# Splitting edge attributes inside the loop of a graph convolution, with one counting column in four built by VectorE

## The chip, the cores and the metric

The kernel runs on one core of one Trainium2 chip. The metric is the device time of one execution in microseconds (us). Three runs of the kernel before took 733.42 to 735.9 us, median 734.44 us.

## The reference, cut to what matters

Two graph layers over 3125 nodes with 16 features and 103125 edges (`src`, `dst`, sorted by `dst`), each edge with 8 attributes:

```python
h   = silu(edge_attr @ W1 + b1)                       # 64 hidden values for each edge
We  = (h @ W2 + b2).reshape(-1, 16, 16)               # a 16x16 matrix for each edge
msg = einsum('ei,eio->eo', x[src], We)
out = segment_sum(msg, dst) / max(count(dst), 1) + x @ root + bias
x   = layernorm(x + silu(layernorm(out) + x))
x   = layernorm(x + log_softmax(gin(relu(gin(x)))))   # gin: segment_sum(x[src], dst), then two small matmuls
```

## The kernel before

**The loop.** The edges are padded to 51 units of 16 tiles of 128 edges. A unit has four quarters of four tiles; Q counts the quarters, 0 to 203. Engines hand work to one another by semaphores in an order written out by hand, in `merged()` of each engine. In each quarter:

- TensorE (L802): `count_tiles` (L734) multiplies two one-hot like operands of each tile into PSUM, so that counts of (source block, destination slot) become columns of a matrix `adjacency`, which the second layer uses instead of gathering again. One operand, `dense_src` (128x128), is sign(column - source + 0.5), that is -1 or +1; the other, `dense_key` (128x150), is 0 or 1. Then `hidden_now` (L748) makes the hidden values of the next quarter, `outer_sums` (L766) the outer products of x and hidden values for each destination slot, and `gather_tiles` (L717) fetches x[src] for two tiles of the next unit by one-hot matmuls. In the first quarter of a unit `group_values` (L779) applies the second weights W2 to the sums of the unit before; in the second, `unit_values` (L788) folds them. Both stand between `count_tiles` and `hidden_now`.
- ScalarE (L1065): `keep_counts` (L1025) copies the counts out of PSUM, `silu_now` the hidden values, `keep_sums` (L1038) the outer sums, and `signs` (L1049) makes the four `dense_src` tiles of quarter Q+2, one ACTIVATE for each tile. `keep_groups` and `keep_values` copy the results of the W2 step once in a unit. `group_values` writes into PSUM bank 1 beside the counts, so `keep_counts` of a first quarter waits for it; `keep_sums` waits for it as well, since it overwrites `z_sb`. `group_values` waits for `keep_sums` of the last quarter of the unit before.
- VectorE (L1457): `count_hots` (L1294) makes the four `dense_key` tiles. `pick` (L1272) takes the gathered values out of PSUM (a multiply with `mask`, L1286, and a reduction, L1291), once for each half of a unit: `pick(u, 1)` in quarter 1 of unit u, `pick(u + 1, 0)` at the end of quarter 3. `place_x` (L1310) makes the moving operand of `outer_sums`, `source_hots` (L1261) the one-hot weights of the gather two units ahead, `tile_hots` a small one-hot. `gather_tiles` waits for the `pick` that empties its PSUM bank; each `pick` waits for its `gather_tiles`.
- GpSimd (L621) fetches x[src] of eight of the sixteen tiles by indirect DMAs (L628), up to three units ahead. SyncE issues all other DMAs; `load_stack` (L504) brings the split attributes of each half unit.

**The start.** Attributes are used as three bf16 parts whose sum is the f32 value. All of them (3.3 MB, three chunks of 128x2176) are loaded at the start (L480) and split there: ScalarE casts (L1017), VectorE subtracts (L1256, L1259), in turn, five steps for each chunk. SyncE stores the parts to DRAM (L519), from where `load_stack` reads them. In VectorE's order the first chunk stands before `stack_weights`, the other two before `pick(0, 0)`, the first pick of the loop. ScalarE waits for all stored parts before its first `signs`.

**The end.** After the loop come the last W2 step, the sums by node (L836), a guard that looks for overflowing counts, the norms, and the second layer twice (L904 mainly).

Of the kernel before, what the change touches and what calls it, by code (L numbers as in the profile page):

```python
# [6 lines left out]
P = 128  # L7
# [32 lines left out]
EA_CHUNKS = 3  # L40
EA_N = EDGE_N * EDGE_F // P
# [23 lines left out]
BY_SIGN = 4  # L65
# [25 lines left out]
assert GUARDS * GUARD == BLOCKS_C * SLOTS and QUARTER == BY_SIGN and H == 1 << H_BITS and P == 1 << P_BITS and SPLITS * REST <= P and UNIT * TILE_SLOTS == P  # L91
assert max(len(r) for r in REACHED + CONV_REACHED) * P <= LP and EA_N % EA_CHUNKS == 0 and STACKED <= EA_N // EA_CHUNKS


def gnn_kernel(nc, x_rows, x_cols, x_nodes, ids, src_all, dst_all, src_rows, tile_bases, side_bases, conv_bases, conv_offsets, dense_bases,
# [7 lines left out]
    with ctx:  # L103
# [18 lines left out]
        ea_parts = nc.dram_tensor("ea_parts", (SPLITS, EDGE_F, EDGE_N), bf16, kind="Internal").ap()  # L122
# [3 lines left out]
        ea_flat = early("ea_flat", [P, EA_N], f32)  # L126
# [22 lines left out]

        split, split_sb = scope()  # L150
        ea_part = [split_sb(f"ea_part{k}", [P, EA_N], bf16) for k in range(SPLITS)]
        ea_left = [[split_sb(f"ea_left{k}{b}", [P, EA_N // EA_CHUNKS], f32) for b in range(2)] for k in range(2)]
        split.close()
# [59 lines left out]
        sign_bias = sb("sign_bias", [P, TILE_N], f32)  # L213
        tile_key = sb("tile_key", [P, TILE_N], f32)
# [10 lines left out]
        src_l = [conv_sb(f"src_l{s}", [P, ONEHOT * P], f16) for s in range(2)]  # L225
        src_hot = [conv_sb(f"src_hot{s}", [P, WHOLE + 1, ONEHOT * P], bf16) for s in range(2)]
# [44 lines left out]
        one_eps = sb("one_eps", [P, 2], f32)  # L271
        over = sb("over", [GUARDS, GUARD], bf16)
# [9 lines left out]
        groups_ps = bank[:, 1, :].rearrange("p (i n) -> p i n", i=2)[:, :, WIDTH:WIDTH + P // 2]  # L282
        conv_ps = bank[:, 3, WIDTH:WIDTH + F]
# [15 lines left out]
        ea_in = [sem(f"ea_in{k}") for k in range(EA_CHUNKS)]  # L299
# [16 lines left out]
        ea_stored = [sem(f"ea_stored{k}") for k in range(EA_CHUNKS)]  # L316
# [143 lines left out]
        def _(sp):  # L460
# [9 lines left out]
            sp.dma_start(src_rows_sb[:, :], src_rows).then_inc(rows_in, 16)  # L470
            sp.wait_ge(x_row_zeroed, 1)
# [6 lines left out]
            n = EA_N // EA_CHUNKS  # L478
            for k in range(EA_CHUNKS):
                sp.dma_start(ea_flat[:, n * k:n * k + n], edge_attr_flat[:, n * k:n * k + n]).then_inc(ea_in[k], 16)  # L480
# [16 lines left out]
            def feed_units():  # L497
                def load_l(u):
                    s = u % 2
                    if u >= 2:  # L500
                        sp.wait_ge(src_hots, u - 1)
                    sp.dma_start(src_l[s][:, :], l_rows[u:u + 1, BY_DMA * P:].to_broadcast([P, ONEHOT * P])).then_inc(l_in[s], 16)

                def load_stack(g):  # L504
                    s = g % 2
                    if g >= 2:
                        sp.wait_ge(hid_made, 2 * (g - 1))
                    chunks = {(STACKED * g) % EA_N // n, (STACKED * g + STACKED - 1) % EA_N // n}
# [1416 lines left out]
```

## Time and profile before

| | |
|---|---|
| median of three runs | 734.44 us |
| time of the profiled execution | 734.98 us |
| its span in the profile | 733.2 us |
| TensorE busy | 631.6 us (86%), 13127 matmuls |
| ScalarE busy | 563.0 us (77%) |
| VectorE busy | 554.4 us (76%) |
| GpSimd busy | 421.1 us (57%) |
| TensorE's clock in the loop | full (2.4 GHz) |

The span divides into a start (to about 62 us), the loop (62 to 595 us, 51 units) and the rest (138 us). "Busy" is counted from the start to the end of instructions that overlap within an engine; the distance from one start to the next is smaller than an instruction's duration. TensorE's ends are modelled, so that a TensorE shown as 100% busy may still wait a little. The idle time in brackets behind a row is that of the engine just before the instruction.

### The profile page before, as it was taken

How to read it: one execution, taken by the hardware profiler on the slowest of the kernel's cores; microseconds unless marked ns; L12 is line 12 of the kernel's file. 1: busy time of each engine (PE TensorE's matmuls, PEld its weight loads, DVE VectorE, ACT ScalarE, POOL GpSimd, SP SyncE). 2: the span in 40 equal slices, each digit the busy share in tenths (PEclk: the TensorE clock that was granted, in tenths of full speed). 3: DMA queues.
4: the chain of work that ended last, by engine and by line, in shares of the span. 5: the costliest groups of instructions: out<-in, count | busy, mean ns of one | idle time of the engine just before them, and what ended most of it. 6: DMA issues, size and time to landing. Idle time of an engine off the chain costs nothing.

```text
span 733.2 us, 32324 instructions
## 1 busy us (share of the span) xinstructions
PE 631.6 (86%) x13127; PEld 572.4 (78%) x13129; DVE 554.4 (76%) x1801; ACT 563.0 (77%) x1565; POOL 421.1 (57%) x412
## 2 busy tenths in 40 slices
PE   0027999999999999999999999999999986397881
PEld 0027999999999999999999999999999953286880
DVE  5857888888888888888888888888888749853234
ACT  0448999999999999999999999999999950101003
POOL 0885777777777777777777777777777000000000
PEclk9977999999999999999999999999999965598895
DMA  8543233223322322222222222222223130100001
GB/s 273 202 155 89 50 69 63 70 51 67 64 68 52 67 65 68 54 64 67 66 56 63 68 64 56 63 68 65 56 63 68 30 82 3 13 4 3 4 4 13
DMA packets 46368, 47.11 MB, mean 64 GB/s; under 512 B 22194, under 2 KB 29617, under 8 KB 45831
## 3 DMA queue, kind: packets, MB, share of 16 engines
q1 hardware_dynamic: 33159, 41.60, 19.9%
q0 software_dynamic: 13056, 3.37, 5.4%
q8 instruction: 108, 1.77, 1.0%
q14 instruction: 45, 0.37, 0.2%
HBM read 39.17 MB, written 5.74 MB: 61 GB/s over the span
## 4 chain that ended last, share of the span: by engine, by line
PE 83%; DVE 11%; ACT 3%; issue 2%; SPq 1%; DMA 0%; DVEq 0%; ACTq 0%
PE bank L727 31%; PE bank L775 17%; PE bank L744 7%; PE bank L904 7%; PE bank L784 7%; PE bank L762 5%; PE bank L729 3%; DVE conv_to_node L1380 1%; ACT ea_part L1017 1%; PE bank L791 1%; DVE ea_left L1256 1%; PE bank L758 1%; DVE ea_left L1259 1%; PE bank L884 1%; DVE span L1193 1%
## 5 line engine op out<-in xcount | busy, mean ns | idle before, releaser
L628 POOL DMA_INDIRECT x_src<-in_x_rows,src_all_sb x408 | 420.9, 1032 | 148.9 <-issue 140.5
L727 PE MATMUL bank<-table_parts,src_hot 128*128 128x128 bf16 x3672 | 255.9, 222 | 14.8 <-DVE picked L1286 14.2
L1054 ACT ACTIVATE dense_src<-iota_all,sign_bias 128x128 bf16<-128x128 f16 x816 | 263.7, 420 | 1.5 <-issue 1.5
L727 PEld LDWEIGHTS bank<-table_parts,src_hot 128*128 128x128 bf16 x3672 | 218.1, 99 | 28.6 <-issue 15.1
L1300 DVE TENSOR_SCALAR dense_key<-iota_all,tile_key 128x150 bf16<-128x150 f16 x816 | 163.3, 271 | 0.0
L1033 ACT ACTIVATE adjacency<-bank 128x600 fp8e4<-128x600 f32 x204 | 146.2, 716 | 5.9 <-PE bank L744 0.7
L775 PE MATMUL bank<-x_slot,hid_now 64*65 64x64 f32 x3264 | 141.3, 226 | 1.0 <-ACT z_sb L1045 0.9
L1286 DVE TENSOR_TENSOR picked<-bank,mask 128x512 f32<-128x512 f32 x102 | 70.5, 692 | 82.8 <-issue 67.9
L1045 ACT ACTIVATE z_sb<-bank 65x512 f32<-65x512 f32 x204 | 124.9, 612 | 0.9 <-PE bank L775 0.9
L775 PEld LDWEIGHTS bank<-x_slot,hid_now 64*65 64x65 f32 x3264 | 113.3, 136 | 11.8 <-issue 1.3
L744 PE MATMUL bank<-dense_key,dense_src 128*128 128x150 bf16 x816 | 88.1, 229 | 3.0 <-DVE dense_key L1300 2.2
L729 PE MATMUL bank<-table_rest,src_hot 128*128 128x128 bf16 x408 | 90.1, 221 | 0.0
L1268 DVE TENSOR_SCALAR src_hot<-src_l,columns_sb 128x1024 bf16<-128x1024 f16 x204 | 89.3, 481 | 0.0
L1320 DVE TENSOR_TENSOR x_slot<-x_src,hot_near 128x256 f32<-128x256 f32 x204 | 85.4, 418 | 1.8
L1023 ACT ACTIVATE hid_now<-bank 128x256 f32<-128x256 f32 x204 | 80.3, 394 | 0.0
L762 PE MATMUL bank<-w_now,stack 104*128 104x64 bf16 x816 | 58.3, 194 | 22.0 <-DMA stack<-ea_parts 21.4
L1291 DVE TENSOR_REDUCE x_src<-picked 128x64 f32<-128x512 f32 x102 | 70.0, 686 | 3.5
L762 PEld LDWEIGHTS bank<-w_now,stack 104*128 104x128 bf16 x816 | 40.4, 97 | 32.9 <-issue 32.1
L904 PEld LDWEIGHTS bank<-node_parts,adjacency 128*128 128x128 fp8e4 x1950 | 53.2, 97 | 12.0 <-DVE node_parts L1680 7.4
L904 PE MATMUL bank<-node_parts,adjacency 128*128 128x48 bf16 x1950 | 54.6, 186 | 8.7 <-DVE node_parts L1680 5.0
L744 PEld LDWEIGHTS bank<-dense_key,dense_src 128*128 128x128 bf16 x816 | 58.8, 98 | 3.7 <-DVE dense_key L1300 2.5
L1124 ACT ACTIVATE gin_cols<-bank 128x128 f32<-128x128 f32 (+1 forms) x6 | 1.9, 310 | 74.9 <-PE bank L921 74.9
(169 smaller groups left out, 442.6 us busy)
## 6 DMA issues: line engine op xcount, KB each, us to landing
stack<-ea_parts SPq DMA_DIRECT2D x306, 48.0 KB
src_l<-l_rows SPq DMA_DIRECT2D x51, 256.0 KB
x_src<-in_x_rows,src_all_sb POOLq DMA_INDIRECT x408
ea_parts<-ea_part SPq DMA_DIRECT2D x9, 544.0 KB, 2.8
ea_flat<-in_edge_attr_flat SPq DMA_DIRECT2D x3, 1088.0 KB, 10.8
dst_all_sb<-in_dst_all SPq DMA_DIRECT2D x1, 408.0 KB, 3.1
tile_bases_sb<-in_tile_bases SPq DMA_DIRECT2D x1, 408.0 KB, 4.2
src_low<-in_side_bases SPq DMA_DIRECT2D x2, 204.0 KB, 4.6
```

Of the source, the lines that this page charges most:

```text
L628: pool.indirect_dma_start(out=x_src[b][:, t, :], out_offset=None, in_=table_x, in_offset=bass.IndirectOffsetOnAxis(ap=src_all_sb[:, UNIT * ...
L727: pe.matmul(gathered_ps(t), src_hot[u % 2][:, c, at:at + P], table_parts[:, c, k, :], start=(c == 0 and k == 0), stop=False, skip_group_ch ...
L729: mm = pe.matmul(gathered_ps(t), src_hot[u % 2][:, WHOLE, at:at + P], table_rest[:, :], start=False, stop=True, skip_group_check=True)
L744: mm = pe.matmul(bank[:, 2 * (Q % 2) + t // 2, at:at + WIDTH], dense_src[Q % AHEAD][:, t, :], dense_key[Q % AHEAD][:, t, :], start=True, s ...
L762: mm = pe.matmul(hidden_ps[:, HIDDEN * t:HIDDEN * t + HIDDEN], stack[g % 2][:, at:at + P], w1_now[:, :], start=True, stop=True)
L775: mm = pe.matmul(z_ps(b, t), hid[Q % 3][side, t, :], x_slot[Q % AHEAD][side, t, :, :].rearrange("p w f -> p (w f)"), start=True, stop=True)
L904: mm = pe.matmul(bank[:, q, cols:cols + SPLITS * F], adjacency[:, c, P * b:P * b + P], node_parts[:, c, :, :].rearrange("p k f -> p (k f)" ...
L1033: act.activation(adjacency[:, :, n * Q:n * Q + n].rearrange("p c (t w) -> p t c w", w=SLOT), bank[:, 2 * (Q % 2):2 * (Q % 2) + 2, :].rearr ...
L1045: act.activation(z_sb[:, :, :].rearrange("p f (b n) -> p f b n", b=2)[:, :, :, n * q:n * q + n], bank[0:K1, 5:7, 0:n * F].rearrange("p b ( ...
L1054: ins = act.activation(dense_src[Q % AHEAD][:, t, :], iota_l[:, 0:P], ACT.Sign, bias=sign_bias[:, tile:tile + 1])
L1268: ins = dve.tensor_scalar(src_hot[s][:, c, :], src_l[s][:, :], columns_sb[:, c:c + 1], None, ALU.is_equal)
L1300: ins = dve.tensor_scalar(dense_key[buf][:, t, :], iota_l[:, 0:KEYS], tile_key[:, tile:tile + 1], None, ALU.is_equal)
```

## The change

Three edits.

1. **Attributes.** They are split in 17 chunks of three units each (128x384 values). Chunk 0 is loaded near the head of SyncE's list and split by VectorE alone before the table; chunk c + 1 is split in unit 3c: cast and subtraction behind `count_hots` of quarter 0, the same in quarter 1 (ahead of `pick(u, 1)`), the last cast in quarter 2. SyncE stores the three parts and loads the next chunk between two `load_stack`. The memsets of `stack`, `hid` and `table_rest` move to the head of VectorE's list, where it waits for the first loads.
2. **The second weights** (`group_values`, `unit_values`) stand behind `outer_sums` instead of before `hidden_now`; their results lie in banks 5 and 6, and three waits for them go. ScalarE does `silu_now` before `keep_groups` and `keep_values`.
3. **Counting columns.** Of each quarter's four `dense_src` tiles ScalarE makes three by Sign. The fourth VectorE makes as a step of -0.5 or +0.5, with its `dense_key` doubled to 0 or 2.

The load of `guard` waits for `conv_kept` in addition, as `gin_cols`, `gin_mid` and `guard` lie elsewhere in SBUF. The diff, cut to its core:

```diff
-EA_CHUNKS = 3
-EA_N = EDGE_N * EDGE_F // P
+EA_UNITS = 3
+EA_CHUNKS = UNITS // EA_UNITS
+EA_E = EDGE_N // EA_CHUNKS
+EA_N = EA_E * EDGE_F // P
-BY_SIGN = 4
+BY_SIGN = 3
+BY_STEP = 4 - BY_SIGN
...
-        groups_ps = bank[:, 1, :].rearrange("p (i n) -> p i n", i=2)[:, :, WIDTH:WIDTH + P // 2]
-        conv_ps = bank[:, 3, WIDTH:WIDTH + F]
+        groups_ps = bank[:, 5, QUARTER * NEAR * F:QUARTER * NEAR * F + P]
+        conv_ps = bank[:, 6, QUARTER * NEAR * F:QUARTER * NEAR * F + F]
```

SyncE:

```diff
+            load_attributes(0)
             sp.wait_ge(x_row_zeroed, 1)
-            for k in range(EA_CHUNKS):
-                sp.dma_start(ea_flat[:, n * k:n * k + n], edge_attr_flat[:, n * k:n * k + n]).then_inc(ea_in[k], 16)
+                def store_parts(c):
                     for m in range(SPLITS):
+                        sp.wait_ge(ea_split[m], c + 1)
+                        sp.dma_start(ea_parts[c:c + 1, m:m + 1, :, :].rearrange("c s k (j n) -> (c s k j) n", n=EA_N),
+                                     ea_part[m][:, :]).then_inc(ea_stored, 16)
+                    if c + 1 < EA_CHUNKS:
+                        load_attributes(c + 1)
+                store_parts(0)
                 sp.wait_ge(table_made, 1)
...
                 for g in range(2, GROUPS):
                     if g % 2 == 0 and g // 2 + 1 < UNITS:
                         load_l(g // 2 + 1)
+                    if g % (2 * EA_UNITS) == 4 and g // (2 * EA_UNITS) + 1 < EA_CHUNKS:
+                        store_parts(g // (2 * EA_UNITS) + 1)
                     load_stack(g)
...
                 sp.wait_ge(guard_moved, 16)
+                sp.wait_ge(conv_kept, UNITS)
```

TensorE, in the loop and in `count_tiles`:

```diff
                         count_tiles(Q)
+                        if Q + 1 < QUARTERS:
+                            hidden_now(Q + 1)
+                        outer_sums(Q)
                         if q == 0 and u:
                             group_values(u - 1)
                         if q == 1 and u:
                             unit_values(u - 1)
-                        if Q + 1 < QUARTERS:
-                            hidden_now(Q + 1)
-                        outer_sums(Q)
...
-                if Q >= 4 and Q % 4 == 3:
-                    pe.wait_ge(conv_kept, Q // 4)
```

ScalarE, in `keep_counts` and `merged`:

```diff
-                if Q >= 4 and Q % 4 == 0:
-                    act.wait_ge(groups_made, Q // 4)
-                if Q >= 4 and Q % 4 == 1:
-                    act.wait_ge(conv_made, Q // 4)
-                for k in range(EA_CHUNKS):
-                    split_attributes(k)
-                for k in range(EA_CHUNKS):
-                    act.wait_ge(ea_stored[k], 16 * SPLITS)
                     keep_counts(Q)
+                    if Q + 1 < QUARTERS:
+                        silu_now(Q + 1)
                     if Q % 4 == 0 and Q:
                         keep_groups(Q // 4 - 1)
                     if Q % 4 == 1 and Q > 1:
                         keep_values(Q // 4 - 1)
-                    if Q + 1 < QUARTERS:
-                        silu_now(Q + 1)
```

VectorE, the split, `count_hots`, `prepare` and `merged`:

```diff
+            def split_attributes(c, steps):
+                for m in steps:
+                    if m == 0:
+                        dve.wait_ge(ea_in, 16 * (c + 1))
+                        if c:
+                            dve.wait_ge(ea_stored, 16 * SPLITS * c)
+                    else:
+                        dve.wait_ge(ea_rest[m - 1], c + 1)
+                    dve.tensor_copy(ea_part[m][:, :], ea_now[:, :]).then_inc(ea_split[m], 1)
+                    if m < SPLITS - 1:
+                        dve.wait_ge(ea_split[m], c + 1)
+                        dve.tensor_tensor(ea_now[:, :], ea_now[:, :], ea_part[m][:, :], ALU.subtract).then_inc(ea_rest[m], 1)
...
+                for t in range(BY_SIGN, QUARTER):
+                    dve.tensor_scalar(dense_src[buf][:, t, :], iota_l[:, 0:P], step_from[:, Q, t - BY_SIGN:t - BY_SIGN + 1], 0.5,
+                                      ALU.is_ge, ALU.subtract)
                 for t in range(QUARTER):
+                    if t < BY_SIGN:
+                        ins = dve.tensor_scalar(dense_key[buf][:, t, :], iota_l[:, 0:KEYS], tile_key[:, tile:tile + 1], None, ALU.is_equal)
+                    else:
+                        ins = dve.tensor_scalar(dense_key[buf][:, t, :], iota_l[:, 0:KEYS], tile_key[:, tile:tile + 1], 2.0, ALU.is_equal, ALU.mult)
...
+                dve.tensor_copy(step_from[:, :, :], src_low[:, :].rearrange("p (n t) -> p n t", t=QUARTER)[:, :, BY_SIGN:])
...
+                split_attributes(0, range(SPLITS))
                 build_table()
-                leave_attributes(0)
                 stack_weights()
                 prepare()
                 source_hots(0, range(WHOLE + 1))
-                for k in range(1, EA_CHUNKS):
-                    leave_attributes(k)
...
                         count_hots(Q)
+                        if u % EA_UNITS == 0 and q < SPLITS and u // EA_UNITS + 1 < EA_CHUNKS:
+                            split_attributes(u // EA_UNITS + 1, [q])
```

## Rows read from the trace of the kernel before

**Rows 1.** Ten units of the loop: span, then busy PE, PEld, DVE, ACT, POOL.

```profile
197.80:302.30 104.50, 104.50 (x2123) 95.93 (x2123) 87.48 (x301) 103.54 (x302) 80.12 (x81) 1.00 0.28 64
```

**Rows 2.** Timeline of one unit, TensorE and ScalarE: start, duration, instruction.

```profile
303.00 0.61 ACT L1045 ACTIVATE z_sb<-bank 65x512 f32<-65x512 f32 x1
303.29 0.43 PE L744 MATMUL bank<-dense_key,dense_src 128*128 128x150 bf16 x4
...
303.48 1.30 ACT L1054 ACTIVATE dense_src<-iota_all,sign_bias 128x128 bf16<-128x128 f16 x4
...
303.66 1.08 PE L784 MATMUL bank<-z_sb,w_now 65*32 65x128 f32 x32
...
304.87 0.70 ACT L1033 ACTIVATE adjacency<-bank 128x600 fp8e4<-128x600 f32 x1
...
310.38 0.68 PE L727 MATMUL bank<-table_parts,src_hot 128*128 128x128 bf16 x9
...
313.73 0.43 PE L744 MATMUL bank<-dense_key,dense_src 128*128 128x150 bf16 x4
```

**Rows 3.** W2 weight loads by line, 202.34 to 411.28 us: busy, mean | idle.

```profile
L784 PEld LDWEIGHTS bank<-z_sb,w_now 65*32 65x32 f32 x640 | 16.3, 109 | 2.9 <-ACT z_sb L1045 0.3
```

**Rows 4.** The timeline of the same unit, VectorE.

```profile
303.49 0.69 DVE L1286 TENSOR_TENSOR picked<-bank,mask 128x512 f32<-128x512 f32 x1 [0.24 <-PE bank L729]
...
306.95 0.76 DVE L1300 TENSOR_SCALAR dense_key<-iota_all,tile_key 128x150 bf16<-128x150 f16 x4
...
307.96 0.22 DVE L1280 TENSOR_TENSOR mask<-src_h,iota_all 128x64 bf16<-128x64 f16 x1
...
309.53 0.69 DVE L1286 TENSOR_TENSOR picked<-bank,mask 128x512 f32<-128x512 f32 x1 [1.35 <-issue]
...
313.93 0.69 DVE L1286 TENSOR_TENSOR picked<-bank,mask 128x512 f32<-128x512 f32 x1 [0.25 <-PE bank L729]
```

**Rows 5.** The timeline of the start.

```profile
20.60 0.91 DVE L1443 MEMSET stack<- 32x1024 bf16 x1
...
22.62 2.40 DVE L1256 TENSOR_TENSOR ea_left<-ea_flat,ea_part 128x2176 f32<-128x2176 f32 x1
...
29.45 0.19 DVE L1240 CAST w_part<-w_f 104x64 bf16<-104x64 f32 x1
...
38.06 1.12 PE L727 MATMUL bank<-table_parts,src_hot 128*128 128x128 bf16 x9 [0.60 <-DVE src_hot L1268]
...
56.65 1.12 PE L727 MATMUL bank<-table_parts,src_hot 128*128 128x128 bf16 x9 [14.16 <-DVE picked L1286]
...
60.45 0.69 DVE L1286 TENSOR_TENSOR picked<-bank,mask 128x512 f32<-128x512 f32 x1 [1.64 <-PE bank L729]
```

**Rows 6.** VectorE's instructions by form; busy us, mean ns of one.

```profile
L1300 DVE TENSOR_SCALAR dense_key<-iota_all,tile_key 128x150 bf16<-128x150 f16 x816 | 163.3, 271 | 0.0
...
L1380 DVE TENSOR_SCALAR conv_to_node<-iota_all,conv_node 128x384 bf16<-128x384 f16 x8 | 2.5, 315 | 0.0
...
L1699 DVE TENSOR_TENSOR slot_sum<-slot_sum,sum_parts 128x160 f32<-128x160 f32 x6 | 2.0, 326 | 0.2
...
L1697 DVE CAST sum_parts<-slot_sum 128x160 bf16<-128x160 f32 x6 | 1.5, 244 | 0.2
...
L1228 DVE TENSOR_TENSOR table_left<-table_left,table_parts 128x512 f32<-128x512 f32 x1 | 0.7, 693 | 0.0
...
L1227 DVE CAST table_parts<-table_left 128x512 bf16<-128x512 f32 x1 | 0.4, 427 | 0.0
```

**Rows 7.** Gathers of 20 units by line; timeline of two gathers and one x_slot.

```profile
L628 POOL DMA_INDIRECT x_src<-in_x_rows,src_all_sb x161 | 161.3, 1002 | 49.1 <-issue 49.1
...
22.95 2.90 POOL L628 DMA_INDIRECT x_src<-in_x_rows,src_all_sb  x1 [0.30 <-issue]
...
568.98 1.24 POOL L628 DMA_INDIRECT x_src<-in_x_rows,src_all_sb  x1 [0.30 <-issue]
...
583.46 0.42 DVE L1320 TENSOR_TENSOR x_slot<-x_src,hot_near 128x256 f32<-128x256 f32 x1
```

More of the change, by code:

```diff
@@ L121, in gnn_kernel @@
         guard_row = nc.dram_tensor("guard_row", (BLOCKS_C, SLOTS), f8, kind="Internal").ap()
-        ea_parts = nc.dram_tensor("ea_parts", (SPLITS, EDGE_F, EDGE_N), bf16, kind="Internal").ap()
+        ea_parts = nc.dram_tensor("ea_parts", (EA_CHUNKS, SPLITS, EDGE_F, EA_E), bf16, kind="Internal").ap()
         under, early = scope()
-        ea_flat = early("ea_flat", [P, EA_N], f32)
         dst_all_sb = early("dst_all_sb", [P, TILE_N], i32)
@@ L148, in gnn_kernel @@
         is_local = early("is_local", [1, 1], i32)
[L150 to L153, printed above, removed]
         general, general_sb = scope()
@@ L213, in gnn_kernel @@
         sign_bias = sb("sign_bias", [P, TILE_N], f32)
+        step_from = sb("step_from", [P, QUARTERS, BY_STEP], f32)
         tile_key = sb("tile_key", [P, TILE_N], f32)
@@ L225, in gnn_kernel @@
         src_l = [conv_sb(f"src_l{s}", [P, ONEHOT * P], f16) for s in range(2)]
+        ea_now = conv_sb("ea_now", [P, EA_N], f32)
+        ea_part = [conv_sb(f"ea_part{k}", [P, EA_N], bf16) for k in range(SPLITS)]
         src_hot = [conv_sb(f"src_hot{s}", [P, WHOLE + 1, ONEHOT * P], bf16) for s in range(2)]
@@ L271, in gnn_kernel @@
         one_eps = sb("one_eps", [P, 2], f32)
+        gin_cols = sb("gin_cols", [P, 4 * P], f32)
+        gin_mid = sb("gin_mid", [P, 4 * P], f32)
+        guard = sb("guard", [GUARDS, GUARD], f8)
         over = sb("over", [GUARDS, GUARD], bf16)
@@ L298, in gnn_kernel @@
         x_node_zeroed = sem("x_node_zeroed")
-        ea_in = [sem(f"ea_in{k}") for k in range(EA_CHUNKS)]
+        ea_in = sem("ea_in")
         x_row_zeroed = sem("x_row_zeroed")
@@ L315, in gnn_kernel @@
         ea_rest = [sem(f"ea_rest{n}") for n in range(SPLITS - 1)]
-        ea_stored = [sem(f"ea_stored{k}") for k in range(EA_CHUNKS)]
+        ea_stored = sem("ea_stored")
         stack_in = [sem(f"stack_in{s}") for s in range(2)]
@@ L1007, in _ @@
             learn_form(act)
-            def split_attributes(k):
-                n = EA_N // EA_CHUNKS
-                at = slice(n * k, n * k + n)
-                act.wait_ge(ea_in[k], 16)
-                for m in range(SPLITS):
-                    if m:
-                        act.wait_ge(ea_rest[m - 1], k + 1)
-                    act.activation(ea_part[m][:, at], ea_left[m - 1][k % 2][:, :] if m else ea_flat[:, at], ACT.Copy).then_inc(ea_split[m], 1)
             def silu_now(Q):
@@ L1182, in _ @@
             dve.memset(one_row[:, :], 1.0)
+            dve.memset(table_rest[:, :], 0.0)
+            for s in range(2):
+                dve.memset(stack[s][0:ONES, :], 1.0)
+            for b in range(3):
+                dve.memset(hid[b][:, :, HIDDEN:], 1.0)
             dve.wait_ge(first_in, 16 * FIRST)
@@ L1450, in merged @@
                 source_hots(0, range(WHOLE + 1))
-                for k in range(1, EA_CHUNKS):
-                    leave_attributes(k)
                 dve.wait_ge(prepared, 1)
```

59 lines of the change are left out of this document (16 added, 43 removed).

## The prediction

> **What bounds the kernel now.** The windows view comes first: in ten units of the loop TensorE is shown busy all the time, ScalarE for 103.5 of 104.5 us, VectorE for 87.5 [rows 1]. Two engines at their limit call for the timeline of one unit, whose period is 10.44 us (313.73 - 303.29). The reader is to see a ring in it. ScalarE's copy of the last outer sums ends at 303.61; the W2 matmuls start at 303.66, right behind it, though the counting matmuls before them were issued from 303.29; ScalarE's next copy of counts starts at 304.87, right behind the W2 matmuls [rows 2]. So in each unit TensorE waits for ScalarE, then ScalarE for TensorE. How long TensorE waits is told by the idle time ahead of the W2 weight loads: 2.9 us in 20 units, 0.145 for each [rows 3]. All else of TensorE's unit is back to back, and its own work is therefore about 10.44 - 0.145 = 10.30 us.
>
> VectorE has two waits in a unit, both ahead of a `pick`: 1.35 us and 0.25 us [rows 4]. From one `pick(u, 0)` to the next it thus works 10.44 - 1.60 = 8.84 us. The first pick of a unit has no room: it ends at 310.22 and the gather that waits for it starts at 310.38 [rows 2, 4], so a pick that starts more than about 0.05 to 0.1 us late (0.05 being what the W2 matmuls needed after their releaser) holds TensorE.
>
> GpSimd's gathers take 1.002 us and 0.305 of issue each, 1.307 together, 10.46 for eight: it is just as full, but its last gather ends at 570.2 and the values are wanted at 583.5, so it is 13 us ahead [rows 7].
>
> At the start the first half of unit 0's gather begins at 38.06, the second only at 56.65, behind a pick that stands after the split of chunks 1 and 2 [rows 5].
>
> **Part 1, the start.** VectorE loses the two large memsets (20.60 to 22.62, about 2.0 us, now in its wait for the first loads) and the split of chunk 0 (22.62 to 29.45, 6.8 us) [rows 5]. It gains the small split. A cast f32 to bf16 takes 0.244 us at 160 values and 0.427 at 512, so 0.36 at 384; a subtraction 0.326 and 0.693, so 0.56 [rows 6]. Five in turn with about 0.03 of semaphore each: 3 x 0.39 + 2 x 0.59 = 2.3 us; `step_from` about 0.3. Net -6.2: the first gather starts at 31.8. Its four tiles at the low clock take some 4.2 us (the second half, in which the clock rose, took 60.45 - 56.65 = 3.8 [rows 5]), the pick 0.8: second half at 36.9, 19.7 earlier. If the clock is high by then, 1.3 more is gained. I take **-20 us**, bounds -19 and -21. SyncE has the three stores ahead of the table's DMAs, but 3.1 MB less is in flight and nothing waits for all stores any more; I cost it at nothing, hidden under `stack_weights` and `prepare`, with the lower bound for the rest.
>
> **Part 2, W2 behind the outer products, one Sign less.** The order breaks the ring: when TensorE reaches `group_values`, `outer_sums` has already waited for the same copy. Four Signs take 1.30 us at 0.42 each, so one adds (1.30 - 0.42) / 3 = 0.29 us [rows 2]; ScalarE drops by 4 x 0.29 = 1.2 to about 9.1 us a unit and binds nothing. What is late next is TensorE itself. Gain: the 0.145 us, in 50 units **-7.2 us**; it cannot be more unless the changed order saves some of TensorE's own time, of which no row tells (bounds 0 and 0.3 a unit). In the last unit, without gathers, ScalarE sets the pace and two Signs go: **-0.6 us**.
>
> **Part 3, VectorE's additions.** Each quarter gets one step of 128 columns. Four key tiles take 0.76 us at 0.27 each, so one adds 0.165 [rows 4, 6]; a step costs the same, 0.67 a unit. The doubled key I cost at nothing over the plain one. For two operations in one instruction no row of this form speaks. Bounds: the rate of the keys, 0.315 - 0.271 us for 234 more columns, 0.19 ns each; or the rate of the subtraction, 1.04 ns each [rows 6], which would add 0.11 for the step and 0.13 for the key. I take the fast one, because the operands' forms are those of the fast row. The Trainium skill (VectorE: DVE Perf Modes, "Mode 4×_2P") draws both operations into the same pass, with which the sum would stay as it is; no run has shown it yet.
>
> In every third unit the split comes on top: cast 0.39 and subtraction 0.47 (its last 0.1 overlaps the next instruction) in quarter 0, the same in quarter 1, a cast of 0.27 in quarter 2: 1.98 us. **The step that decides:** all of this lies between `pick(u, 0)` and `pick(u + 1, 0)`. There VectorE needs 8.84 + 0.67 = 9.5 us in two units of three, which TensorE's 10.30 covers, and 8.84 + 0.67 + 1.98 = 11.5 in the third. The first pick has no room and VectorE cannot work ahead of it, as each pick waits for its gather; so slack of the other two units isn't usable. TensorE stalls 11.49 - 10.30 - 0.05 = 1.14 us in each split unit. Queued behind the split on VectorE are `place_x` of quarter 0, for which the outer products wait (still in time by about 0.1 us), and `pick(u, 1)`, late by 0.7. Units 3 to 45 are 15 such: **+17.1 us** (bounds: 0 if the split fits in gaps that I don't see, 1.6 us each if every instruction also meets a GpSimd access). In unit 0 step and first split hold up only the first outer products: 0.17 + 0.86 = **+1.0 us**.
>
> SyncE's added store and load between two `load_stack` are four issues in three units; it waits for TensorE's hidden matmuls for most of the loop, so nothing. The guard's extra wait ends about 4 us later than its load starts now, and the load is needed 11 us after that: nothing.
>
> **Sum:** -20 - 7.2 - 0.6 + 17.1 + 1.0 = -9.7, against the profiled execution's 734.98: 725.3; the median lies 0.5 below it, so **724.7 us**.
>
> **Rivals.**
> *A, VectorE keeps up.* The split's instructions cost less than their rows or TensorE's unit is longer than 10.30. For it: VectorE idles 1.6 us a unit, 4.8 in three, and the additions are 4.0 in three. Against: the wait is needed where it stands. Time: 724.7 - 17.1 = 707.6; half of it 716.
> *B, GpSimd becomes the bound (slower).* The row in which VectorE ran 22.62 to 25.02 shows a gather that took 2.90 us, to 0.83 after VectorE's end [rows 5, 7], against 1.00 on average: VectorE's large instructions hold the gather up. With the loop starting 20 us earlier and GpSimd no earlier, `place_x` of the last unit comes at 583.5 - 9.1 = 574.4, and GpSimd, whose gather at 22.95 is the fifth of 408, needs an average pitch below (574.4 - 2 - 22.95) / 404 = 1.36 us, with 2 us allowed for the last transfer. Now it is 1.307. If each of the split's instructions held one up for all its length, 1.98 us in 24 gathers, that is 1.39: last values at 587, total 737. It decides from 1.36, and the kernel is slower than before from about 1.38. Against: the steps and casts are short, and few fall on the moment at which a gather needs VectorE out of the way. The Trainium skill (SBUF — State Buffer, "SBUF: two separate sides") has this as a lock on a shared port, held for a whole VectorE instruction in a two-port mode or with two SBUF inputs, which keeps GpSimd from writing descriptors; the trace agrees in that 2.90 us. By it all added casts, subtractions and steps speak against this change.
> *C, the two-operation forms are slow.* 0.24 us a quarter, 0.96 a unit: 9.5 becomes 10.5 in plain units (stall 0.1 to 0.2) and 12.45 in split ones (2.1): 15 x 0.96 + 35 x 0.1 = 18 more, 743.
> *D, the 0.145 us aren't had,* because TensorE waits elsewhere or the new order costs it as much: 732.
>
> **How the numbers follow.** The forecast 0.52; A with its half way 0.22; B 0.10; C 0.06; D 0.10. A measurement of this kernel can tell 0.3%, 2.2 us. Faster: the forecast, A, most of D: 0.84; same 0.05; slower 0.11. The range takes in most of A and D and the bounds of the start, and reaches just short of B: 709 to 736.
>
> **What would show it.** First gather at about 32, second half at about 37, the first pick behind it at about 40 us. Plain units of 10.3 us and units of 11.4 us every third, with VectorE's pick in the latter without idle time before it and TensorE's first gather matmul waiting for `picked`. ScalarE with about 1.2 us of waits a unit. GpSimd's gathers without waits from unit 3 on and some 10 us ahead at the end. Units all alike would mean A; VectorE waiting for `x_src` B; key tiles above 0.8 us for four C. It is wrong if the picks of split units wait.

## The result and the profile after

The changed kernel takes **729.84 us** (median of 14 runs, 725.28 to 733.38) against 734.95 of the kernel before on the same chips: ratio 0.9932, 95% interval 0.9911 to 0.9954. It is 0.7% faster; the forecast was 1.4% (724.7 us). The profiled execution took 732.31 us with a span of 730.4, one of the longer ones.

The first part of the page is read first, then the windows view of the stretch of [rows 1], which now holds 9.7 units.

```profile
PE 631.7 (86%) x13127; PEld 573.1 (78%) x13129; DVE 604.9 (83%) x2085; ACT 494.8 (68%) x1351; POOL 420.7 (58%) x412
```

```profile
197.80:302.30 104.50, 101.25 (x2055) 93.22 (x2052) 96.59 (x346) 91.82 (x255) 80.00 (x79) 1.00 0.33 75
```

In [rows 1] TensorE was busy for all of the 104.50 us and ScalarE for nearly all. Now TensorE has 3.25 us of idle time, ScalarE 12.7, and VectorE went from 87.5 to 96.6. Who holds TensorE up stands in the waits (us in total, times, longest):

```profile
DVE picked L1274 <- DVE mask L1268: 28.9, 31, 1.0
...
PE bank L729 <- DVE picked L1274: 16.9, 32, 1.0
...
POOL x_src L630 <- DVE x_slot L1314: 7.4, 7, 1.3
```

TensorE's gather waits for VectorE's pick 16.9 us in 32 waits, about two in each of the 15 units that hold a split. In the other units the pick is early again: 31 times VectorE is idle ahead of it for some 0.9 us. The timeline of VectorE in split unit 12 shows both picks of the unit and the next unit's first:

```profile
169.69 0.69 DVE L1274 TENSOR_TENSOR picked<-bank,mask 128x512 f32<-128x512 f32 x1 [0.92 <-DVE mask L1268]
...
171.81 0.25 DVE L1287 TENSOR_SCALAR dense_src<-iota_all,step_from 128x128 bf16<-128x128 f16 x1
171.97 0.59 DVE L1292 TENSOR_SCALAR dense_key<-iota_all,tile_key 128x150 bf16<-128x150 f16 x3
172.48 0.25 DVE L1294 TENSOR_SCALAR dense_key<-iota_all,tile_key 128x150 bf16<-128x150 f16 x1
172.65 0.35 DVE L1244 CAST ea_part<-ea_now 128x384 bf16<-128x384 f32 x1
173.03 0.56 DVE L1247 TENSOR_TENSOR ea_now<-ea_now,ea_part 128x384 f32<-128x384 f32 x1
...
175.80 0.68 DVE L1274 TENSOR_TENSOR picked<-bank,mask 128x512 f32<-128x512 f32 x1
...
178.29 0.35 DVE L1244 CAST ea_part<-ea_now 128x384 bf16<-128x384 f32 x1
...
181.11 0.69 DVE L1274 TENSOR_TENSOR picked<-bank,mask 128x512 f32<-128x512 f32 x1
```

From first pick to first pick this unit takes 181.11 - 169.69 = 11.42 us, and inside it VectorE never waits: it is the bound. TensorE pays at the two gathers behind the picks:

```profile
176.63 0.66 PE L729 MATMUL bank<-table_parts,src_hot 128*128 128x128 bf16 x9 [0.56 <-DVE picked L1274]
...
181.94 0.66 PE L729 MATMUL bank<-table_parts,src_hot 128*128 128x128 bf16 x9 [0.35 <-DVE picked L1274]
```

With the first picks of all units the run falls into four stages that can be set beside the prediction. In the kernel before, pick(0, 1), pick(1, 0) and pick(50, 0) start at 60.45, 69.08 and 581.21 us, in the changed one at 41.16, 51.85 and 578.58.

| stage | before | after | change | predicted |
|---|---|---|---|---|
| to pick(0, 1) | 60.45 | 41.16 | -19.3 | -20 |
| to pick(1, 0) | 8.63 | 10.69 | +2.1 | +1.0 |
| 49 units, to pick(50, 0) | 512.13 | 526.73 | +14.6 | +17.1 - 7.1 = +10.0 |
| the rest of the span | 152.0 | 151.8 | -0.2 | -0.6 |

In the third stage plain units take 10.36 or 10.38 us (10.44 to 10.45 before), the 15 split units 11.42 to 11.69, 11.55 on average, and units 2 and 25 take 10.89 and 10.71. Unit 2 has one more instruction of VectorE, which the kernel before has too: behind the last quarter of unit 1 it fills the unused columns of `adjacency`.

```profile
64.45 1.44 DVE L1466 TENSOR_SCALAR adjacency<-iota_all 128x2400 fp8e4<-128x2400 f16 x1
```

From its start to the next one's are 1.37 us, and VectorE's sum between the two first picks is 8.84 + 0.67 + 1.37 = 10.88, what the unit takes. In the kernel before, where the sum is only 8.84 + 1.37, unit 2 took 10.61, 0.16 longer than its neighbours; no run tells why.

### The profile page after: what moved, and what is told of

It is laid out like the page before. It is cut to its first block, busy times and chain, and to the rows that moved or that the text cites. A ratio compares the mean times of both kernels' runs of the same rounds, so it can differ in the third digit from the quotient of the medians.

```text
span 730.4 us, 32312 instructions
## 1 busy us (share of the span) xinstructions
PE 631.7 (86%) x13127; PEld 573.1 (78%) x13129; DVE 604.9 (83%) x2085; ACT 494.8 (68%) x1351; POOL 420.7 (58%) x412
## 4 chain that ended last, share of the span: by engine, by line
PE 56%; DVE 33%; issue 7%; DMA 1%; SPq 1%; ACT 1%; DVEq 0%
PE bank L729 21%; PE bank L775 9%; PE bank L904 7%; DVE src_hot L1256 6%; PE bank L784 5%; DVE picked L1274 5%; DVE dense_key L1292 5%; PE bank L744 4%; DVE x_slot L1314 4%; PE bank L762 2%; PE bank L731 2%; DVE dense_key L1294 2%; DVE dense_src L1287 2%; DVE conv_to_node L1374 1%; DVE ea_part L1244 1%
## 5 line engine op out<-in xcount | busy, mean ns | idle before, releaser
L729 PE MATMUL bank<-table_parts,src_hot 128*128 128x128 bf16 x3672 | 255.1, 221 | 18.5 <-DVE picked L1274 16.9
L729 PEld LDWEIGHTS bank<-table_parts,src_hot 128*128 128x128 bf16 x3672 | 223.3, 100 | 36.8 <-issue 30.9
L1040 ACT ACTIVATE dense_src<-iota_all,sign_bias 128x128 bf16<-128x128 f16 x612 | 199.8, 397 | 0.0
L1019 ACT ACTIVATE adjacency<-bank 128x600 fp8e4<-128x600 f32 x204 | 143.5, 703 | 25.0 <-PE bank L744 25.0
L1292 DVE TENSOR_SCALAR dense_key<-iota_all,tile_key 128x150 bf16<-128x150 f16 x612 | 123.9, 270 | 0.0
L1031 ACT ACTIVATE z_sb<-bank 65x512 f32<-65x512 f32 x204 | 120.1, 589 | 2.7 <-PE bank L775 2.5
L1013 ACT ACTIVATE hid_now<-bank 128x256 f32<-128x256 f32 x204 | 75.8, 372 | 0.0
L904 PEld LDWEIGHTS bank<-node_parts,adjacency 128*128 128x128 fp8e4 x1950 | 53.7, 98 | 10.3 <-DVE node_parts L1671 7.4
L1294 DVE TENSOR_SCALAR dense_key<-iota_all,tile_key 128x150 bf16<-128x150 f16 x204 | 57.4, 281 | 0.0
L1287 DVE TENSOR_SCALAR dense_src<-iota_all,step_from 128x128 bf16<-128x128 f16 x204 | 57.4, 281 | 0.0
```

The costliest lines, as they stand in the source:

```text
L729: pe.matmul(gathered_ps(t), src_hot[u % 2][:, c, at:at + P], table_parts[:, c, k, :], start=(c == 0 and k == 0), stop=False, skip_group_ch ...
L904: mm = pe.matmul(bank[:, q, cols:cols + SPLITS * F], adjacency[:, c, P * b:P * b + P], node_parts[:, c, :, :].rearrange("p k f -> p (k f)" ...
L1019: act.activation(adjacency[:, :, n * Q:n * Q + n].rearrange("p c (t w) -> p t c w", w=SLOT), bank[:, 2 * (Q % 2):2 * (Q % 2) + 2, :].rearr ...
L1031: act.activation(z_sb[:, :, :].rearrange("p f (b n) -> p f b n", b=2)[:, :, :, n * q:n * q + n], bank[0:K1, 5:7, 0:n * F].rearrange("p b ( ...
L1040: ins = act.activation(dense_src[Q % AHEAD][:, t, :], iota_l[:, 0:P], ACT.Sign, bias=sign_bias[:, tile:tile + 1])
L1292: ins = dve.tensor_scalar(dense_key[buf][:, t, :], iota_l[:, 0:KEYS], tile_key[:, tile:tile + 1], None, ALU.is_equal)
```

## The experiments

All nine change the kernel after, except e5, which changes the kernel before. The last three columns are read from each one's profiled execution: pick(0, 1) to pick(1, 0), the usual period of plain units / mean of the split units, and the 49 units together.

| kernel | median us | ratio to before (95%) | unit 0 | units | 49 units |
|---|---|---|---|---|---|
| before | 734.95 | 1 | 8.63 | 10.45 | 512.1 |
| after | 729.84 | 0.9932 (0.9911-0.9954) | 10.69 | 10.37 / 11.55 | 526.7 |
| e1 no split in the loop | 710.91 | 0.9672 (0.9641-0.9703) | 8.77 | 10.38 | 509.9 |
| e2 no step | 719.91 | 0.9789 (0.9745-0.9833) | 10.63 | 10.37 / 10.87 | 516.2 |
| e3 split spread | 720.02 | 0.9789 (0.9758-0.9820) | 11.39 | 10.36, 10.50, 10.65 | 515.0 |
| e4 old W2 step | 730.35 | 0.9928 (0.9904-0.9951) | 10.88 | 10.42 / 11.49 | 527.3 |
| e5 before + W2 step | 732.87 | 0.9961 (0.9944-0.9977) | 9.60 | 10.38 | 509.1 |
| e6 old W2, no step | 719.05 | 0.9773 (0.9754-0.9793) | 10.55 | 10.43 / 10.80 | 516.7 |
| e7 spread, no step | 713.53 | 0.9703 (0.9686-0.9720) | 11.56 | 10.38 | 510.3 |
| e8 e7, chunk 1 later | 711.43 | 0.9671 (0.9654-0.9688) | 8.69 | 10.38 | 509.8 |
| e9 split a quarter later | 728.66 | 0.9901 (0.9884-0.9918) | 9.69 | 10.37 / 11.52 | 526.5 |

**e1, no split in the loop.** It leaves out the split of chunks 1 to 16 and their loads: the parts of chunk 0 are stored for every chunk. DMA stores stay.

```diff
-                        if u % EA_UNITS == 0 and q < SPLITS and u // EA_UNITS + 1 < EA_CHUNKS:
-                            split_attributes(u // EA_UNITS + 1, [q])
...
-                        sp.wait_ge(ea_split[m], c + 1)
+                        sp.wait_ge(ea_split[m], 1)
...
-                    if c + 1 < EA_CHUNKS:
-                        load_attributes(c + 1)
```

> The changed kernel with no cast or subtraction in the loop: only chunk 0 is split, and its parts are stored for every chunk, so the attributes of all later edges are wrong; the loads of later chunks go too, the 51 stores stay. Theory 1 (ring of first picks: TensorE stalls only by the VectorE work that stands between two first picks of a unit): every unit takes the plain unit's 10.37 us, the 15 split units lose 1.18 us each and unit 0 about 1 us, so about 711 us. Theory 2 (the stall comes from GpSimd's gathers being held up and holding VectorE up, and from the stores between the stack loads, not from the amount of VectorE's work): the stores are still there, so a good part of the stall stays, 718 to 726 us.

Measured 710.91 us, 18.9 below the changed kernel, as Theory 1 has it. The stretch of [rows 1] here:

```profile
197.80:302.30 104.50, 104.50 (x2137) 96.44 (x2135) 95.31 (x344) 93.88 (x264) 80.02 (x81) 1.00 0.32 73
```

TensorE is busy throughout while VectorE and ScalarE both have some 10 us of room, and the unit is 10.38 us, not 10.30. So 10.38 is TensorE's own work in a unit; e2, e5, e7 and e8 have the same period with other loads on VectorE and ScalarE. The split costs 526.7 - 509.9 = 16.8 us in the 49 units and 1.9 in unit 0.

**e2, no step.** Four Signs a quarter on ScalarE, all keys 0 or 1, no `step_from`.

```diff
-BY_SIGN = 3
+BY_SIGN = 4
```

> The changed kernel with all four Signs on ScalarE again and no step on VectorE. Theory 1: between first picks of a split unit VectorE has 0.67 us less to do, so split units fall from 11.55 to about 10.8 us; plain units stay at 10.37, since behind the outer products the W2 step no longer ties the two engines together and ScalarE's 10.2 us fit; about 718 us, so the step makes the changed kernel slower. Rival 3 (ScalarE's load was what bound the loop, and the step is what brings the gain): ScalarE with 10.2 us of work and a wait for the W2 matmuls falls behind, units of 10.5 us or more, 731 to 736 us.

719.91 us, 9.9 less than the changed kernel: Theory 1, with 1.9 more than it said. Plain units stay at 10.37, so the Sign that the step takes from ScalarE was not needed; split units fall from 11.55 to 10.87. The third part of the change costs 15 x 0.68 = 10.2 us and brings nothing that a run here shows.

**e3, the split spread.** A chunk's three steps stand in three units, so from unit 1 on none has more than 0.86 us of it.

```diff
+SPLIT_AT = {}
+for c in range(1, EA_CHUNKS):
+    for m, at in enumerate((4 * (3 * c - 4) + 2, 4 * (3 * c - 3), 4 * (3 * c - 2))):
+        SPLIT_AT.setdefault(max(at, 0), []).append((c, m))
...
-                        if u % EA_UNITS == 0 and q < SPLITS and u // EA_UNITS + 1 < EA_CHUNKS:
-                            split_attributes(u // EA_UNITS + 1, [q])
+                        for c, m in SPLIT_AT.get(Q, []):
+                            split_attributes(c, [m])
```

> The changed kernel with the three steps of a chunk's split in three different units (quarter 2 of unit 3c-1, quarter 0 of 3c, quarter 0 of 3c+1), same instructions. Theory 1: VectorE needs 9.51 + 0.86 = 10.37 us between first picks in every unit, which just fits the 10.37 + 0.05, so all units 10.4 us, 711 to 714 us. Theory 2 (contention with GpSimd or the stores): the same accesses happen, only at other times, so most of the stall stays: 722 to 730 us.

720.02 us, 9.8 below the changed kernel. Theory 1 had 16 to 19, Theory 2 at most 8, and neither range holds. By the prediction's rows VectorE needs 8.84 + 0.67 + 0.86 = 10.37 in the fullest unit, which is just TensorE's 10.38. Units 5 and 6 do take 10.38, but from unit 9 on the units take 10.36, 10.50 and 10.65 in turn. In those of 10.50 and 10.65 VectorE is never idle: it is the bound, and its instructions take longer. The same pair of `src_hot` and the gather beside it, in unit 6 (10.38) and in unit 12 (10.67):

```profile
115.54 0.87 DVE L1260 TENSOR_SCALAR src_hot<-src_l,columns_sb 128x1024 bf16<-128x1024 f16 x2
115.63 1.20 POOL L634 DMA_INDIRECT x_src<-in_x_rows,src_all_sb  x1 [0.30 <-issue]
...
177.85 0.94 POOL L634 DMA_INDIRECT x_src<-in_x_rows,src_all_sb  x1 [0.30 <-issue]
178.40 1.04 DVE L1260 TENSOR_SCALAR src_hot<-src_l,columns_sb 128x1024 bf16<-128x1024 f16 x2
```

Where VectorE starts first the gather takes longer (1.20 against 0.94), where the gather starts first VectorE does (1.04 against 0.87). In unit 12 another such pair takes 0.95 and the cast 0.48 instead of 0.35, together more than the 0.29 us by which the unit is longer. So the contention of Theory 2 is there, and Theory 1 priced the stall too low by leaving out what the gathers cost VectorE; e7 below shows that this costs nothing where VectorE has 0.67 us of room. In unit 0 two steps fall on quarter 0, and it is 0.7 us longer still than the changed kernel's.

**e4, the second weights' step as before** in order, banks and waits; three Signs, step and splits as changed.

```diff
-                        if Q + 1 < QUARTERS:
-                            hidden_now(Q + 1)
-                        outer_sums(Q)
                         if q == 0 and u:
                             group_values(u - 1)
                         if q == 1 and u:
                             unit_values(u - 1)
+                        if Q + 1 < QUARTERS:
+                            hidden_now(Q + 1)
+                        outer_sums(Q)
```

> The changed kernel with the W2 step where it was (ahead of the hidden matmuls, in banks 1 and 3, with its waits), three Signs and the splits as changed. Theory 1a (behind the outer products the same matmuls cost TensorE 0.07 us a unit more by their order, which took back half of the 0.145 us): plain units 10.30 us, split units unchanged as VectorE sets them, 35 x 0.07 = 2.5 us less, about 727 us; with one Sign less the ring of the two engines is loose already. Rival 1b (TensorE's own unit was always 10.37 and the idle time ahead of the W2 weights was not all a wait): plain units 10.37 to 10.45, 730 to 733 us.

730.35 us, 0.5 above the changed kernel, with intervals that overlap: Rival 1b, and Theory 1a's plain units of 10.30 do not come. Plain units are 0.05 us longer, split units 0.07 shorter. Ahead of the W2 weight loads 2.5 us of idle time stay in 20 units, though ScalarE has one Sign less to make in each quarter (2.8 with four Signs, in e6). So it is mostly the order that makes TensorE wait there, and little of it is ScalarE's load:

```profile
L786 PEld LDWEIGHTS bank<-z_sb,w_now 65*32 65x32 f32 x640 | 16.3, 110 | 2.5
```

**e5, the kernel before with the W2 step alone:** four Signs, old start, old attributes. The diff is that of the change in `count_tiles`, `group_values`, `keep_counts` and the two loops.

> The kernel before with Part 2 alone, and of that only the second weights: their matmuls behind the outer products, groups and values in their own banks, the two waits of ScalarE and the one of TensorE gone; four Signs, start and attributes as before. Theory 1 (the 0.145 us ahead of the weight loads is mostly no wait, about 0.07 us a unit can be had, and ScalarE with four Signs has 10.2 to 10.35 us a unit): plain units of 10.37 to 10.40 us, total 731.0 to 733.0. Rival 1b (the prediction's ring: 0.145 us a unit): units of 10.30, total 727 to 728. Rival 1c (ScalarE with four Signs is the bound once the ring is gone): units of 10.44, total 734 to 736.

732.87 us: 2.5 below the kernel before, and its 49 units are 3.0 shorter. None of its eight runs (730.62 to 734.55) comes near the 727 to 728 of Rival 1b. Its row for the W2 weight loads, over about the 20 units of [rows 3], and the stretch of [rows 1]:

```profile
L782 PEld LDWEIGHTS bank<-z_sb,w_now 65*32 65x32 f32 x640 | 16.3, 109 | 1.3
```

```profile
197.80:302.30 104.50, 104.50 (x2136) 96.41 (x2134) 88.73 (x303) 104.50 (x303) 80.06 (x81) 1.00 0.27 64
```

The idle time ahead of the loads falls from 2.9 us [rows 3] to 1.3, by 0.08 in a unit, and the unit from 10.45 to 10.38, by 0.07. The other 0.065 a unit stays where nothing is waited for any more. ScalarE is shown as busy all the time with four Signs, and the unit is as long as in e1, where it has 10 us of room in ten units: it does not bind. Rival 1c is out as well.

**e6, old W2 step and four Signs;** of the change only start and split are left. It is e4's diff and e2's together.

> The kernel after with the second weights' step, banks and waits as before and four Signs a quarter, so only the new start and the split in the loop stay. Theory 1 (parts add up): plain units of 10.44 us as in the kernel before, split units of 10.85 to 10.9 as without the step, since VectorE's 8.84 + 1.98 us set them; total 719.9 + 34 x 0.07 = 722.3, within 721.3 and 723.3. Rival (the waits of ScalarE fall on the split units too, and the stalls add up): split units of 10.95 to 11.0, total 724 to 725. If start and split are all that the change earns, this kernel is faster than the changed one by 7 to 8 us.

719.05 us, 3 less than Theory 1 had and 5 less than the rival, and no different from e2's 719.91. Part of that is the start: this execution came to pick(0, 1) at 38.66, e2's at 39.77. In the 49 units plain units 0.05 to 0.06 longer than e2's, split units 0.07 shorter. On top of the split the new order therefore earns only 0.5 us in the 49 units without the step (516.7 against 516.2) and 0.6 with it (e4, 527.3 against 526.7). It saves TensorE time where TensorE is the bound and lengthens the units in which VectorE is; why it does the second, no run here tells.

**e7, e3 and e2 together:** splits spread, four Signs.

> The kernel after without the step (four Signs) and with each chunk's three split steps in three different units, as in the spread experiment. VectorE needs 8.84 us + at most 0.86 = 9.7 between two first picks. Theory 1 (only what stands between two first picks beyond 10.3 us costs anything): all units from the third on of 10.36 to 10.40 us, total 711 to 714, about as without any split. Rival (VectorE and GpSimd hold each other up, so that units with a split step still stall by 0.1 to 0.25 as in the spread experiment): 715 to 718.

713.53 us, all units from unit 3 on at 10.36 to 10.38 but three single ones (10.67 to 10.80). Unit 2, with the filling of `adjacency`, takes 11.09 (8.84 + 0.86 + 1.37 = 11.07). That is Theory 1; against e3, whose units have 0.67 us more of VectorE's work, it is 6.5 us faster.

**e8, as e7, but chunk 1's three steps in quarters 2, 4 and 5** in place of 0, 0 and 4.

```diff
-        SPLIT_AT.setdefault(max(at, 0), []).append((c, m))
+        SPLIT_AT.setdefault((2, 4, 5)[m] if c == 1 else at, []).append((c, m))
```

> As the spread kernel without the step, but the first chunk split in the loop has its three steps in quarters 2, 4 and 5 in place of 0, 0 and 4. Theory 1 (unit 0 is long because VectorE's split stands ahead of the first place_x, the first outer products come late and TensorE stays at half its clock for longer): unit 0 (first pick to first pick) of 12.0 to 12.6 us instead of some 16, total 3 to 4 us below the spread kernel without the step, 708 to 711. Rival (the low clock of the first ten microseconds comes either way): unit 0 of 14.5 to 16, total within 1 us of it.

**711.43 us**, the fastest that computes all splits: 18.4 us below the changed kernel and 23.9 below the kernel before on its chip. Unit 0 is 2.9 us shorter than e7's (11.96 from first pick to first pick), the total 2.1, less than the 3 to 4 of Theory 1. The timeline of VectorE in a unit with a split step:

```profile
132.08 0.69 DVE L1278 TENSOR_TENSOR picked<-bank,mask 128x512 f32<-128x512 f32 x1 [0.40 <-DVE mask L1272]
...
134.87 0.35 DVE L1248 CAST ea_part<-ea_now 128x384 bf16<-128x384 f32 x1
135.26 0.56 DVE L1251 TENSOR_TENSOR ea_now<-ea_now,ea_part 128x384 f32<-128x384 f32 x1
...
142.46 0.69 DVE L1278 TENSOR_TENSOR picked<-bank,mask 128x512 f32<-128x512 f32 x1 [0.77 <-DVE mask L1272]
```

The period is 10.38 with the split in it, and the pick behind it still has 0.77 us of idle time ahead of it. Without the step, the split costs 0.50 us in one unit of three (e2, 10.87 against 10.37) and nothing when it is spread over the three (e7, e8).

**e9, the split one quarter later** (quarters 1, 2 and 3), same units.

```diff
-                        if u % EA_UNITS == 0 and q < SPLITS and u // EA_UNITS + 1 < EA_CHUNKS:
-                            split_attributes(u // EA_UNITS + 1, [q])
+                        if u % EA_UNITS == 0 and q and u // EA_UNITS + 1 < EA_CHUNKS:
+                            split_attributes(u // EA_UNITS + 1, [q - 1])
```

> The kernel after with the same three split steps in the same units, one quarter later: quarters 1, 2 and 3 in place of 0, 1 and 2 (the third still ahead of the next unit's first pick). Theory 1 (only the sum of VectorE's work between two first picks counts, not where in the unit it stands; unit 0 alone also suffers from work ahead of its first place_x): units 3, 6 to 45 still 11.4 to 11.7 us, the others 10.38, unit 0 of 12.5 to 14 us instead of 15.5, total 727 to 729. Rival (it is the place that costs: what stands ahead of place_x of quarter 0 and of pick(u, 1) holds TensorE up there, and later in the unit VectorE has room): split units of 10.8 to 11.1, total 718 to 723.

728.66 us. Split units are 11.52 on average, the 49 units 526.5 against 526.7: inside a unit the place makes no difference, only the sum between two first picks does: Theory 1. What its profile wins in the loop is unit 0, 1.0 us shorter; the ratios' intervals overlap.

**Unit 0 and the clock.** The windows view around it; the last columns are granted clock (1.00 is 2.4 GHz, 0.50 is 1.2), DMA share and GB/s. The changed kernel:

```profile
42.00:44.00 2.00, 0.53 (x8) 0.44 (x8) 1.97 (x8) 0.06 (x1) 1.70 (x2) 0.97 0.08 8
44.00:46.00 2.00, 1.14 (x18) 0.97 (x17) 1.93 (x9) 0.91 (x2) 1.39 (x3) 0.50 0.30 65
46.00:48.00 2.00, 2.00 (x22) 2.00 (x21) 2.00 (x9) 1.47 (x4) 1.70 (x2) 0.50 0.16 30
48.00:50.00 2.00, 2.00 (x27) 1.66 (x27) 2.00 (x9) 0.98 (x2) 1.39 (x3) 0.50 0.04 4
50.00:52.00 2.00, 2.00 (x36) 1.89 (x32) 0.59 (x3) 1.47 (x4) 1.70 (x2) 0.83 0.08 6
```

and e1:

```profile
40.00:42.00 2.00, 0.20 (x3) 0.21 (x4) 1.93 (x9) 0.00 (x0) 1.39 (x3) 1.00 0.06 4
42.00:44.00 2.00, 1.97 (x38) 1.79 (x36) 2.00 (x11) 1.73 (x5) 1.64 (x2) 0.88 0.29 60
44.00:46.00 2.00, 2.00 (x23) 1.67 (x22) 2.00 (x10) 1.17 (x4) 1.45 (x2) 0.50 0.17 34
46.00:48.00 2.00, 2.00 (x36) 1.89 (x35) 0.83 (x5) 1.43 (x5) 1.70 (x2) 0.76 0.12 8
```

Both fall to the lower level after a stretch in which TensorE waited (0.20 us busy from 40 to 42 in e1, 0.53 from 42 to 44 in the changed kernel). In e1 it is then busy at once and the low stretch lasts 0.48 + 2 + 0.96 = 3.4 us (0.48 being the share of the window's 2 us at 0.50 that makes a mean of 0.88). In the changed kernel the first outer products wait for `x_slot`, which stands behind the split on VectorE:

```profile
44.92 1.15 PE L775 MATMUL bank<-x_slot,hid_now 64*65 64x64 f32 x16 [0.86 <-DVE x_slot L1314]
```

TensorE is busy for only 1.14 us of the window 44 to 46, and the low stretch lasts 0.1 + 6 + 0.7 = 6.8 us. By estimate the added 3.4 us at half speed hold back up to 1.7 us of work. By the same sum e2 and e7, whose split stands in the same place, have 6.8 us too, and e8 and e9, where it is not ahead of the first `place_x`, have 3.4 again.

## Why the prediction was half right

**The start** came as forecast. VectorE reached the first gather at 31.81 against 31.8 predicted, the second half at 37.19 against 36.9:

```profile
31.81 1.12 PE L729 MATMUL bank<-table_parts,src_hot 128*128 128x128 bf16 x9 [1.55 <-DVE src_hot L1256]
...
37.19 1.12 PE L729 MATMUL bank<-table_parts,src_hot 128*128 128x128 bf16 x9 [0.95 <-DVE picked L1274]
```

The pick behind it is 19.3 us earlier, not 20: 0.3 is lost ahead of the second half, 0.2 in it (41.16 - 37.19 = 3.97 us to the pick, 3.80 before [rows 5]), and 0.2 stood for a clock that would by then have risen. What the prediction calls the low clock is half the pace; the granted clock reads 1.00 in all windows of 2 us from 30 to 42 us.

**"Gain: the 0.145 us, in 50 units -7.2 us" is the step that failed.** It took all idle time ahead of the W2 loads [rows 3] for the wait on ScalarE. e5 shows that 0.065 of it stays without a wait and 0.07 to 0.08 was to be had, -3.0 us in 49 units. The same row of the changed kernel, over 19 of its units, says so too (1.3 / 19 = 0.07):

```profile
L784 PEld LDWEIGHTS bank<-z_sb,w_now 65*32 65x32 f32 x608 | 15.4, 109 | 1.3
```

The wait was there; its price was half of what was put down, 3.3 us of the 7 by which the profiled execution missed. And on top of the split even this half is mostly lost: undoing the new order changes the 49 units by 0.5 or 0.6 us (e6, e4). "Its own work is therefore about 10.44 - 0.145 = 10.30 us" fell with it: it is 10.38. Rival D had the doubt, but only as all or nothing.

**"Split units stall by 1.14 us"** held: 11.55 - 10.37 = 1.18, in 15 units +17.7 against +17.1. Two small errors partly cancel: VectorE took 11.55, not 11.49, and TensorE's unit is 10.37, not 10.30 with 0.05 of room. The mechanism is shown by e1 (without the split 10.38), e9 (moved, the same) and e2 against e7 and e8 (without the step, together 10.87, spread 10.38).

**The step at 0.165 us and the doubled key at nothing** were right, so rival C is out. Both forms take 281 ns, the plain key 270 (`Mode 4×_2P` of the Trainium skill's VectorE: DVE Perf Modes, both operations in the same pass, agrees to 11 ns):

```profile
L1292 DVE TENSOR_SCALAR dense_key<-iota_all,tile_key 128x150 bf16<-128x150 f16 x612 | 123.9, 270 | 0.0
...
L1294 DVE TENSOR_SCALAR dense_key<-iota_all,tile_key 128x150 bf16<-128x150 f16 x204 | 57.4, 281 | 0.0
L1287 DVE TENSOR_SCALAR dense_src<-iota_all,step_from 128x128 bf16<-128x128 f16 x204 | 57.4, 281 | 0.0
```

What the prediction did not ask is whether ScalarE still needed relief once the ring was open: by its own numbers four Signs make 9.1 + 1.2 = 10.3 us a unit, no more than it gave TensorE. The step's 0.67 us a unit lies wholly in the stall of the split units, 10 of the 17 us (e2).

**Unit 0 at +1.0** was +2.1: the wait of 0.86 was there, the longer stretch at the lower clock was not thought of. **The last unit at -0.6** is not to be seen (-0.2, and in the profiles of the eleven kernels that stage takes anything from 149.1 to 153.0 us). Two single units, 2 and 25, add 0.7 that no step of the sum had. Of this unit 2 follows from the prediction's own rule, with a row that it left out.

Together: 0.7 (start) + 1.1 (unit 0) + 3.3 (ring) + 0.6 (splits) + 0.7 (single units) + 0.4 (end) = 6.8 of the 7.0 us between 725.3 and 732.3. The median missed by 5.1 only, since it lies 2.5 below the profiled execution, where the prediction allowed 0.5; that is luck.

**Rival B, GpSimd,** did not come. Its last gather and the `x_slot` at the head of the last unit:

```profile
567.26 0.94 POOL L630 DMA_INDIRECT x_src<-in_x_rows,src_all_sb  x1 [0.30 <-issue]
```

```profile
580.99 0.42 DVE L1314 TENSOR_TENSOR x_slot<-x_src,hot_near 128x256 f32<-128x256 f32 x1
```

It is 12.8 us ahead, as before (13). In seven places it even waits for VectorE's `x_slot` (7.4 us in all), so it is held back by the loop and does not hold it back. But VectorE's instructions do lengthen gathers. In split unit 12 a gather takes 0.94 us beside counting tiles, 1.33 beside a subtraction of the split and a pick, and 1.64 beside a cast, an `x_slot` and two `src_hot`, of which the last ends at 179.76:

```profile
174.12 0.94 POOL L630 DMA_INDIRECT x_src<-in_x_rows,src_all_sb  x1 [0.30 <-issue]
175.37 1.33 POOL L630 DMA_INDIRECT x_src<-in_x_rows,src_all_sb  x1 [0.30 <-issue]
...
178.25 1.64 POOL L630 DMA_INDIRECT x_src<-in_x_rows,src_all_sb  x1 [0.30 <-issue]
```

Over the stretch of [rows 7] the mean is 1.030 us against 1.002, and over all 408 gathers 1.031 against 1.032: the rows show at most 0.03 us a gather. With 0.305 of issue that is a pitch of 1.335, not far below the 1.36 at which the rival decides. The lock of the Trainium skill (SBUF — State Buffer, "SBUF: two separate sides") goes to whichever of the two starts first and blocks the other; with this agree the gathers beside a `src_hot` or a subtraction, and the two orders in the rows of e3. The same section of the Trainium skill limits the case of two SBUF inputs to GpSimd instructions that read SBUF, a condition that the prediction left out. What the contention costs VectorE stood in the prediction only as the upper bound of the split's price, 1.6 us a unit.

**Rival A** is out by the split units; VectorE does keep up where the split is spread and the step is gone (e8), whose 711 us lies between A's 716 and 707.6; with the step, the spread split took 720 (e3).

## What to carry to other kernels

Where an engine may not run ahead of a point that comes once in a period, its slack cannot be saved up: sum its work between two such points, for the fullest period, and spread periodic work until that sum fits with a few tenths of a microsecond to spare, since instructions can take longer in the loop than in the rows that priced them (e3). Idle time ahead of an instruction is the price of a wait only as far as it vanishes when the wait does; take the same row from a stretch in which nothing is waited for and subtract it. Relieving an engine is worth something only if it still binds after the other parts of the change, so the parts are priced one on top of the other: here the relief alone cost 10 us.

## What the runs showed of the hardware that was not expected

- The granted clock in the windows does not always tell the pace. In the window 38 to 40 us of the changed kernel it reads 1.00, while nine matmuls take 1.16 or 1.17 us as in the first half of the gather; e1 takes 0.66 for the same nine, also at 1.00. From the start of this second half to the pick the profiled executions of the changed kernel, e3 and e4 take 4.0 to 4.3 us, those of e1, e2 and e6 to e9 take 2.4: 1.5 to 1.9 us less, and e9's code is that of the changed kernel up to there.

```profile
38.00:40.00 2.00, 2.00 (x21) 2.00 (x20) 1.34 (x4) 0.00 (x0) 1.70 (x2) 1.00 0.08 8
```

```profile
37.06 0.66 PE L727 MATMUL bank<-table_parts,src_hot 128*128 128x128 bf16 x9 [0.95 <-DVE picked L1272]
```

- The changed kernel's runs lie 8.1 us apart (725.3 to 733.4), the five of e7 1.3, the four of e1 2.0 and the six of e9 2.0. Split units in its profile take 11.42 or up to 11.69 us, and part of that is VectorE's instructions beside a gather: the second cast of the split takes 0.35 us in unit 12 (11.42), 0.48 in unit 21 (11.66). Whether the run time hangs on this is not shown, and e9, with split units as long, speaks against it.
- In several kernels one to three single units behind unit 2 take 0.2 to 0.4 us longer, often the pick with idle time that nothing in the profile explains ("issue", 1.25 us in unit 25 of the changed kernel and of e9). Their cause stays open.
